# Logit stores of a graph network issued by ScalarE instead of SyncE

**Profiler page.** How to read it: one execution, slowest core, us unless ns; L and a number is a source line. 1 busy time by engine, 2 the same in 40 slices (tenths; PEclk the granted TensorE clock), 3 DMA queues, 4 the chain that set the end, 5 groups by cost and what they waited for, 6 DMA issues and landing times. The chain is left out here.

```text
span 5771.1 us, 48713 instructions
## 1 busy us (share of the span) xinstructions
PE 3706.4 (64%) x11888; PEld 1439.7 (25%) x11888; DVE 4052.3 (70%) x7794; ACT 1455.5 (25%) x2536; POOL 3343.3 (58%) x2995
## 2 busy tenths in 40 slices
PE   2554435777777755787787746777767646656663
PEld 1111112333333322333333312222222212111111
DVE  6777215777777755777777747888888868776665
ACT  0001112333333322343343312333333320000000
POOL 3887757777777334344443154545545237777777
PEclk9776757888888867898898767878888778777776
DMA  2111423444444322333333222323323212222221
GB/s 101 28 31 49 144 84 97 114 118 119 116 121 118 95 69 64 81 102 92 91 101 88 70 63 65 85 71 83 81 76 79 75 50 65 59 57 57 57 54 41
DMA packets 370712, 463.48 MB, mean 80 GB/s; under 512 B 141316, under 2 KB 176344, under 8 KB 370432
## 3 DMA queue, kind: packets, MB, share of 16 engines
q1 hardware_dynamic: 282624, 370.07, 21.2%
q0 software_dynamic: 87808, 90.29, 8.2%
HBM read 333.91 MB, written 126.14 MB: 80 GB/s over the span
## 5 line engine op out<-in xcount | busy, mean ns | idle before, releaser
L775 POOL TENSOR_TENSOR step_small<-step_small,half_power 128x8 f32<-128x8 f32 x147 | 260.1, 1769 | 1424.4 <-DVE step_small L1304 1423.8
L759 POOL DMA_INDIRECT step_stage<-normed,src_pos x784 | 792.5, 1011 | 256.1 <-issue 228.9
L1269 DVE TENSOR_TENSOR_SCAN step_msg<-step_fl,step_msg 128x512 f32<-128x512 bf16 x510 | 645.9, 1279 | 54.5 <-DVE step_zmax L1409 11.6
L302 POOL DMA_INDIRECT first_stage<-in_x,dst_n x392 | 550.5, 1404 | 119.4 <-issue 119.4
L1002 PE MATMUL step_ps_e<-step_ut,we 64*128 64x512 f32 x1176 | 416.6, 763 | 261.9 <-DVE step_ut L1285 252.9
L759 POOL DMA_INDIRECT step_stage<-table,src x392 | 390.9, 997 | 151.4 <-issue 118.3
L1567 POOL DMA_INDIRECT rel_stage<-x,src_pos x392 | 399.2, 1018 | 134.2 <-issue 119.2
L1574 POOL DMA_INDIRECT result<-rel_y,slot_node x392 | 390.8, 997 | 119.4 <-issue 119.0
L768 POOL DMA_INDIRECT step_stage<-in_x,slot_node x392 | 392.0, 1000 | 114.7 <-issue 111.7
L1683 DVE SCALAR_TENSOR_TENSOR rel_sel<-rel_rel,rel_relcol,rel_ps_p 128x512 f32<-128x512 bf16 x392 | 274.7, 745 | 211.2 <-PE rel_ps_p L1625 209.4
L1245 DVE TENSOR_TENSOR step_msg<-step_ps_e,step_node 128x512 f32<-128x512 f32 x588 | 376.6, 682 | 39.4 <-PE step_ps_e L1002 21.7
(11 more groups left out here) (352 smaller groups left out, 7527.8 us busy)
## 6 DMA issues: line engine op xcount, KB each, us to landing
step_ea<-in_ea SPq DMA_DIRECT2D x147, 256.0 KB
step_fl<-goes SPq DMA_DIRECT2D x147, 256.0 KB, 3.8
step_wb<-weights SPq DMA_DIRECT2D x294, 128.0 KB
step_ht<-state SPq DMA_DIRECT2D x147, 256.0 KB, 7.1
state<-step_new SPq DMA_DIRECT2D x98, 256.0 KB, 2.0
normed<-step_normal SPq DMA_DIRECT2D x98, 256.0 KB, 6.3
step_ends<-end SPq DMA_DIRECT2D x294, 64.0 KB, 4.7
first_image<-in_x SPq DMA_DIRECT2D x14, 910.0 KB, 8.9
```

The source lines that it names most:

```text
L302: pool.indirect_dma_start(stage[:, i % 4, u, :], None, dram["x"][:, :], bass.IndirectOffsetOnAxis(ap=g.dst_n[:, i * J + u:i * J + u + 1], ...
L759: pool.indirect_dma_start(stage[:, i % STAGES, u, :], None, table[:, :], bass.IndirectOffsetOnAxis(ap=idx[:, i * J + u:i * J + u + 1], axis=0)
L775: pool.tensor_tensor(small[:, b % 2, 2], small[:, b % 2, 1], g.half_power[:], ALU.pow).then_inc(power, 1)
L1269: dve.tensor_tensor_scan(out, fl[:, b % 2, s * 512:(s + 1) * 512], out, start, ALU.mult, ALU.add).then_inc(scanned, 1)
```

**Starting point.**

| what | us |
|---|---|
| median of 3 runs (lowest, highest) | 5776.7 (5771.84, 5778.34) |
| profiled execution, its span | 5772.89, 5771.1 |
| VectorE busy | 4052.3 (70%) |
| TensorE matmul busy | 3706.4 (64%) |
| GpSimd busy | 3343.3 (58%) |
| ScalarE busy | 1455.5 (25%) |
| step 0, 1200 to 1900 us: GpSimd waits for VectorE before its power | 42.6 (7 times) |
| step 1, 2150 to 3050 us: VectorE's celu waits for e | 63.7 (36 times) |
| step 2, 3350 to 4300 us: VectorE's celu waits for e | 56.5 (31 times) |

**Reference program.**

```python
def _mhta(x, src, dst, edge_attr, Wn, We, Wa, Ws, b):
    xp = x @ Wn
    ep = (edge_attr @ We).reshape(-1, HEADS, DIM)
    x_j = xp[src].reshape(-1, HEADS, DIM)
    x_i = xp[dst].reshape(-1, HEADS, DIM)
    wa = Wa.reshape(HEADS, 3, DIM)
    alpha = (jnp.einsum('ehc,hc->eh', x_i, wa[:, 0]) + jnp.einsum('ehc,hc->eh', ep, wa[:, 1])
             + jnp.einsum('ehc,hc->eh', x_j, wa[:, 2]))
    alpha = jax.nn.leaky_relu(alpha, NEG_SLOPE)
    amax = jax.ops.segment_max(alpha, dst, num_segments=N)
    alpha = jnp.exp(alpha - amax[dst])
    denom = jax.ops.segment_sum(alpha, dst, num_segments=N)
    alpha = alpha / (denom[dst] + 1e-16)
    msg = (alpha[:, :, None] * ep * x_j).reshape(-1, HC)
    return jax.ops.segment_sum(msg, dst, num_segments=N) @ Ws + b
...
for _ in range(TIME_STEP):          # 3
    m = jax.nn.celu(_mhta(xc, src, dst, edge_attr, Wn, We, Wa, Ws, b))
    h = _gru_step(m, h, Wih, Whh, bih, bhh)
    xc = _layernorm(h, gamma, beta)
```

**Change tried.** The two stores leave SyncE's program and stand in ScalarE's, each right behind the copy that makes its data, with a wait for that copy's end. Sizes, addresses and semaphores of the transfers are the same, and the loads keep their order on SyncE.

```diff
--- before.py
+++ after.py
@@ -846,13 +846,6 @@
                         sp.dma_start(z[:, :, 0:w], d[:, a * BLK:(a + k) * BLK].rearrange("h (p x) -> p h x", p=P)
                                      ).then_inc(z_loaded, 16)
 
-                def store_src(b):
-                    sp.wait_ge(src_out, b + 1)
-                    for s in range(2):
-                        at = b * BLK + s * HALF
-                        sp.dma_start(g.d_lsrc[:, at:at + HALF], lsb[s * HEADS:(s + 1) * HEADS, b % 2, :]
-                                     ).then_inc(src_saved[b % 2], 16)
-
                 def store_weights(n):
                     a, k = GROUPS[n]
                     sp.wait_ge(w_ready, n + 1)
@@ -866,12 +859,6 @@
                 def store_rows(b):
                     sp.wait_ge(scaled, b + 1)
                     sp.dma_start(rows(g.tables[t], b), normal[:, b % 2]).then_inc(x_saved[b % 2], 16)
-
-                def store_dst(b):
-                    sp.wait_ge(dst_out, b + 1)
-                    for h in range(HEADS):
-                        sp.dma_start(g.d_ldst[h, b * BLK:(b + 1) * BLK].rearrange("(q e) -> q e", e=P),
-                                     ldt[h * J:(h + 1) * J, b % 2, :]).then_inc(dst_saved[b % 2], 16)
 
                 def store_y(b):
                     sp.wait_ge(yscaled, b + 1)
@@ -890,8 +877,6 @@
                     sp.dma_start(g.d_lde.rearrange("h (p x) -> p h x", p=P), glob[0][:]).then_inc(lde_saved, 16)
                 for time in range(-1, SLOTS_OF_TIME + 1):
                     nxt, j, gb, q, y, z = (BLOCK_AT.get(time - x) for x in (-1, 0, 1, 2, 3, 4))
-                    if 0 <= time < NB:
-                        store_src(time)
                     if time + 1 in GROUP_AT:
                         load_group(GROUP_AT[time + 1])
                     if nxt is not None:
@@ -904,7 +889,6 @@
                         store_y(z)
                     if y is not None and not last_step:
                         store_rows(y)
-                        store_dst(y)
                     if first and 0 <= time < NB:
                         store_own(time)
                     if time in GROUP_AT:
@@ -1121,6 +1105,11 @@
                     act.wait_ge(projected, i + 1)
                     need(act, src_saved[i % 2], 32 * (i // 2))
                     act.activation(lsb[:, i % 2, :], ps_x[0:2 * HEADS, :], ACT.Copy).then_inc(src_out, 1)
+                    act.wait_ge(src_out, i + 1)
+                    for s in range(2):
+                        at = i * BLK + s * HALF
+                        act.dma_start(g.d_lsrc[:, at:at + HALF], lsb[s * HEADS:(s + 1) * HEADS, i % 2, :]
+                                      ).then_inc(src_saved[i % 2], 16)
 
                 def node_part(b, c):
                     for s in range(2):
@@ -1157,6 +1146,10 @@
                     act.wait_ge(dst_turned, b + 1)
                     need(act, dst_saved[b % 2], 64 * (b // 2))
                     act.activation(ldt[:, b % 2, :], ps_dt, ACT.Copy).then_inc(dst_out, 1)
+                    act.wait_ge(dst_out, b + 1)
+                    for h in range(HEADS):
+                        act.dma_start(g.d_ldst[h, b * BLK:(b + 1) * BLK].rearrange("(q e) -> q e", e=P),
+                                      ldt[h * J:(h + 1) * J, b % 2, :]).then_inc(dst_saved[b % 2], 16)
 
                 def tighten(i):
                     act.wait_ge(gathered[i % STAGES], before[i % STAGES] + P * (i // STAGES + 1))
```

**Effect.** Run time went up by 1.6%.

The kernel after the change takes 5871.19 us (median of 4 runs, 5862.79 to 5883.56), the kernel before 5777.52 us (4 runs, 5771.84 to 5783.20). The ratio is 1.0162, 95% interval 1.0149 to 1.0175: about 94 us slower. The profiled execution after is the longest of its runs, 5883.56 us with a span of 5881.7 us, so the profiled spans differ by 5881.7 − 5771.1 = 110.6 us, more than the medians do.

A forecast was written before the change was run, and what follows sets the result against it. The prediction took the blocks' loop through TensorE, ScalarE and VectorE, where celu waits for e, as the bound in steps 1 and 2. Sum: 5776.7 + 56 − 10, near 5822 us, range 5782 to 5856.

The forecast's parts named there:

- the main mechanism: On ScalarE, two store issues and a wait for the copy come between copy and e, delaying e straight on the loop.
- 80 slots in steps 1 and 2 at 0.7 us each, 56 us: Over both whole steps, e starts 0.7 us later in an estimated 80 slots where celu waits: 56 us lost.
- the delay would vanish in step 0: In step 0 GpSimd's gathers fill the slot, VectorE keeping it waiting only 42.6 of 700 us; no delay counted.
- The 10 us that earlier loads were to give back: SyncE issues loads about 4 us earlier, cutting some of VectorE's 92.2 us waits before the edge weighting; 10 us off.
- the destination stores cost nothing: On ScalarE, four destination issues of 2.06 us fit into its 2.71 us wait for gate r; nothing counted.

**Why the prediction was wrong in size.**

The direction and the main mechanism held; the size did not, and three terms of the sum missed. About 5822 us was forecast, some 46 us up (56 lost, 10 back), with a range to 5856 us; 5871.19 us was measured, 94 us up.

- **Main cause: the source store delays e on the loop of the blocks.** Each block runs a chain through TensorE, ScalarE and VectorE and back. In it VectorE's celu waits for e, which ScalarE makes right after it has copied the next block's source logits. ScalarE takes its program in order, so the two store issues and the wait for the copy's end now stand between that copy and the activations for e. After the change ScalarE waited there 105.5 us in 124 blocks, and celu's waits rose from 230.5 to 332.1 us. When all stores stayed on SyncE and ScalarE only made one useless copy at that place (e 0.79 us after the source copy in the slot read), the ratio to the kernel before was 1.0163 (1.0146 to 1.0180), against 1.0162 (1.0149 to 1.0175) for the change. With the stores on ScalarE but behind e it was 1.0020.
- **The term that was mis-sized: 80 slots in steps 1 and 2 at 0.7 us each, 56 us.** The count was about right: ScalarE stood still ahead of e 41 + 41 = 82 times in these steps. The price was not. The 0.7 us ran from e's old start to the end of SyncE's two issues in one slot before the change, so it held the lost overlap of 0.10 us and 0.6 us behind the copy's end. Measured behind the copy's end, ScalarE stood 42.6 + 28.4 = 71.0 us, 0.87 us a block; with the 0.10 us that makes an estimate of 82 × 0.97 = 79.5 us. In step 1 SyncE's load issues fell on the same moment, and in the slot shown a pair took 0.83 us instead of SyncE's 0.58. The two steps grew by 68.2 + 26.8 = 95.0 us in the profile of the change and by 78.6 to 85.3 us in three other kernels with about the same loss (the change with SyncE's loads held back to their old place, the source stores moved alone, and the useless copy alone). What adds to e's delay there is not isolated: in step 1 the waits for the hidden part of the gates (hn) also rose, from 20.7 us in 8 waits to 42.9 in 32.
- **That the delay would vanish in step 0 was wrong.** It was put at nothing because GpSimd's gathers fill the slot and GpSimd rarely waited for VectorE. But before the change celu waited for e there too, 77.2 us in 47 blocks. ScalarE stood 34.4 us ahead of e in step 0 after the change, and the step grew by 13.8 us (12.3 to 20.7 in the other three kernels). That the gathers hid the rest was not tested.
- **The 10 us that earlier loads were to give back did not come.** VectorE's waits for the load of the attention weights did fall, from 92.2 to 59.5 us. But in the kernel where no transfer moved and only e came later they fell to 66.9 us too, so the fall needs no earlier load: a wait that shrinks because VectorE now stands elsewhere is no gain. With SyncE's loads held back to their old place the ratio was 1.0145 (1.0128 to 1.0162), an interval that overlaps the one of the change.
- **That the destination stores cost nothing was right.** Moved alone, they gave a ratio of 0.9993 (0.9981 to 1.0004); in the slot shown their issues fell into the time in which ScalarE waits for gate r.
- **The slower gates are not an added cost that the runs show.** With 2.67 us idle ahead of them, instead of 1.64 us, gate r's first pair of products took 1.81 us instead of 1.13 us in the slots compared; the granted clock over the pair was 0.58 instead of 1.00, so most of it ran at 1.2 GHz, the lower of TensorE's two levels. Extra products ahead of the gates brought the mean of gate r's second product from 899 back to 676 ns and the waits for hn from 85.3 to 33.7 us, and the ratio was still 1.0153. In its profile steps 0 and 1 were 23.9 us shorter, and step 2 10.4 us longer, than in the profile with SyncE's loads held back; why step 2 grew was not found.

The Trainium skill says in "DMA: Bandwidth & Descriptors", section "Issuing engines are not separate DMA queues", that starting transfers on several engines saves only the sequencer's time for starting them. This case agrees, and that time was worth nothing here: with the destination stores moved alone SyncE was spared four issues a block in steps 0 and 1 (2.06 us in the slot shown before), and the time stayed within 0.2%. The time that ScalarE now spends on the source stores was on the loop.

**What to carry to other kernels.**

Issuing takes time on the engine that issues (0.85 us a block here, with the wait for the copy), and an engine that is busy 25% of the span can still be the one that a loop waits for. Before a transfer is put behind the instruction that makes its data, look at what comes next on that engine and who waits for it; issuing the same two stores one place later, behind e, was worth 1.4% here (ratio 1.0020 instead of 1.0162). To size such a delay, count every turn of the loop, also in the stretch where another engine seems to hide it, and do not take the issue time from an engine and a moment at which the issues met no others.

**What was not expected of the hardware.**

- ScalarE's DMA issues took longer when SyncE issued at the same time: single issues lasted up to 1514 ns in the change, and 507 ns at most when SyncE waited for them. The median hardly moved (264 and 250 ns).
- TensorE's granted clock fell with more idle time in the slots. The idle time ahead of gate r's first products rose from 211.9 us over the span to 303.8 with the change, and the granted clock of step 1 went from 0.85 to 0.80. The mean of gate r's second product went from 709 to 899 ns, and to 853 ns when only ScalarE was delayed.
